# Batch 3's shared expert in pieces among the routed experts, down weights laid out in 4096-byte runs, and two small moves on GpSimd

### What is the reference?

```python
# layer 0
h = bi_wkv(x, side, side, w0, u0, cond)
scores = softmax(h @ gate_w.T); topk_w, topk_i = top_k(scores, 6)
for e in range(64):                    # at most CAP = 64 tokens of each
    y[e] = (silu(buf[e] @ w_gate[e]) * (buf[e] @ w_up[e])) @ w_down[e]   # 512 -> 352 -> 512
shared = silu(h @ sw_gate) * (h @ sw_up) @ sw_down                       # 512 -> 704 -> 512
x = x + combine(y, topk_w) + shared
# layer 1
x = x + ffn(bi_wkv(x, side, side, w1, u1, cond))                         # 512 -> 2048 -> 512
# bi_wkv: den = den_forward + den_backward + exp(min(u + k, 30)), without the doubled own term
#         out = sigmoid(r) * num / max(den, 1e-8) * (0.8 + 0.2 * tf)
```

### Which lines change?

Four things are changed:

1. The shared expert of batch 3 no longer stands between the routing and the first expert. Its six gate and up tiles are computed in groups 1 to 6 of the experts (bank 6 and 7), one tile to a group, cut into three pieces behind the first three experts of the group. Its four down tiles follow in the same way in groups 7 to 10. Its rows go to a tensor of their own in DRAM (`late_rows`), written once after group 10, and are added to batch 3's sum ahead of layer 1's last chunk. The rows of `acc_even` for batch 3 are set to zero at the beginning instead.
2. The first 256 rows of each expert's down weights are laid out on the host so that each partition reads one run of 4096 bytes instead of two of 2048.
3. The last sum of the WKV denominator (`den + eu`) is on GpSimd instead of VectorE.
4. The second gather of a group is issued at its second expert, ahead of GpSimd's WKV sums, instead of at its third.

```diff
-                sp.dma_start(dn_raw[:, s, 0:2 * C].rearrange("p (k c) -> p k c", k=2),
-                             moe_down[e.n][0:2 * P, :].rearrange("(k p) c -> p k c", p=P)).then_inc(dn_in[s], DMA)
-                sp.dma_start(dn_raw[0:I - 2 * P, s, 2 * C:3 * C], moe_down[e.n][2 * P:I, :]).then_inc(dn_in[s], DMA)
+                sp.dma_start(dn_raw[:, s, 0:2 * C], moe_down[e.n]).then_inc(dn_in[s], DMA)
+                sp.dma_start(dn_raw[0:I - 2 * P, s, 2 * C:3 * C], moe_tail[e.n]).then_inc(dn_in[s], DMA)
...
+            sp.wait_ge(S["zero_ready"], 1)
+            for tt in range(TT):
+                sp.dma_start(sum_even[NT - T + tt * P:NT - T + (tt + 1) * P, :], y_sh[:, 0, :]).then_inc(S["acc_init"], DMA)
...
             store_x0(B - 1)
-            for tt in range(TT):
-                store_rows(B - 1, tt)
             load_gu(Expert(0, 4))
...
-            with sp.Fori(1, E // 4 - 1) as i:
+            with sp.Fori(1, LATE_END + 1) as i:
+                expert_group(i)
+            sp.wait_ge(S["late_y_ready"], TT)
+            sp.dma_start(late_rows.rearrange("(t p) c -> p t c", p=P), late_y).then_inc(S["late_sent"], DMA)
+            with sp.Fori(LATE_END + 1, E // 4 - 1) as i:
                 expert_group(i)
...
                 pool.tensor_tensor(den[:, :], den[:, :], den_b[:, :], ALU.add).then_inc(S["den_added"], 1)
+                pool.wait_ge(S["den_added"], unit + 1)
+                pool.tensor_tensor(den[:, :], den[:, :], eu[:, :], ALU.add).then_inc(S["den_ready"], 1)
                 pool.wait_ge(S["scans_done"], unit + 1)
...
-            def step(e, gathers=True, scatters=True):
-                if gathers and e.off % 2 == 0:
-                    gather(e + 4)
-                if scatters:
-                    scatter(e + -2)
...
+                    e = Expert(i, base + off)
+                    if gathers and off < 2:
+                        gather(e + (4 + off))
+                    if not first or off >= 2:
+                        scatter(e + -2)
...
-            shared_h(B - 1, 0)
-            shared_h(B - 1, 1)
             slot_rounds(B - 1, 0, 8)
...
+            def late_h(m, rows=P):
+
+                up = bank[7][:, :] if rows == P else bank[6][SLAST:2 * SLAST, :]
+                dst = h_sh[0:rows, m, :] if isinstance(m, int) else h_sh[0:rows, bass.ds(m, 1), :]
+                vec.wait_ge(S["sh_silu_ready"], (B - 1) * SM + m + 1)
+                V.tensor_tensor(dst, silu_sh[0:rows, :], up, ALU.mult).then_inc(S["late_h_ready"], 1)
...
+            def add_late(half):
+
+                vec.wait_ge(S["xc_in"], DMA)
+                vec.wait_ge(S["xpart_ready"], half + 1)
+                at = slice(half * CH // 2, (half + 1) * CH // 2)
+                V.tensor_tensor(xa[:, at], xa[:, at], xc[:, at], ALU.add).then_inc(S["xsum_ready"], 1)
...
+                if last:
+                    turn_rows(b, 2)
+                    turn_rows(b, 3)
+                    turn_mask(b)
+                    turn_slots()
+                    pe.wait_ge(S["idx_ready"], 1)
+                    tokens(Expert(0, 0), first=True)
+                    return
...
+            def late_gate_up(m, off):
+
+                if off == 0:
+                    pe.wait_ge(S["late_h_ready"], m)
+                for j in ((0, 1), (2,), (3,))[off]:
+                    for side in range(2 if m < SM - 1 else 1):
+                        at = (m * 2 + side) * P
+                        mm = pe.matmul(bank[6 + side][:, :], sgu[:, j, at:at + P], x0[:, j * T:(j + 1) * T],
+                                       start=j == 0, stop=j == NJ - 1)
+                if off == 2:
+                    mm.then_inc(S["sh_gu_done"], 1)
+
+            def late_down(tt, off):
+
+                if off == 0:
+                    pe.wait_ge(S["late_h_ready"], SM)
+                    pe.wait_ge(S["late_y_ready"], tt)
+                for k in ((0, 1, 2), (3, 4), (5,))[off]:
+                    rows = P if k < SM - 1 else SLAST
+                    mm = pe.matmul(bank[7][:, :], h_sh[0:rows, k, tt * P:(tt + 1) * P], sdn[0:rows, k, :],
+                                   start=k == 0, stop=k == SM - 1)
+                if off == 2:
+                    mm.then_inc(S["sh_d_done"], 1)
...
+            for m in range(SM):
+                group(0, base=4 * (1 + m), late=lambda off: late_gate_up(m, off))
+            for tt in range(TT):
+                group(0, base=4 * (1 + SM + tt), late=lambda off: late_down(tt, off))
```

More of the change, by code:

```diff
@@ L48, in fours, with adaln_ffn_kernel @@
         return self.i + self.off // 4
-def adaln_ffn_kernel(nc, x_u, side_u, x_rows, cond, wkv_w, wkv_u, gate_w, moe_gu, moe_down,
+def adaln_ffn_kernel(nc, x_u, side_u, x_rows, cond, wkv_w, wkv_u, gate_w, moe_gu, moe_down, moe_tail,
                      shared_gu, shared_down, ffn_w, ident, expert_iota, pair_expert, token_key,
@@ L61, in adaln_ffn_kernel @@
     XR = C + E
-    I = moe_down.shape[1]
+    I = 2 * P + moe_tail.shape[1]
     GUW = NJ * 2 * I
@@ L76, in adaln_ffn_kernel @@
     acc_odd = nc.dram_tensor("acc_odd", (2 * (NT + CAP), HC), F32, kind="Internal").ap()
+    late_rows = nc.dram_tensor("late_rows", (T, C), F32, kind="Internal").ap()
     sum_even, sum_odd = (a.rearrange("(n h) c -> n (h c)", h=2) for a in (acc_even, acc_odd))
@@ L134, in adaln_ffn_kernel @@
             silu_sh = sb("silu_sh", [P, T], stack=early)
+            x0 = sb("x0", [P, NJ * T], stack=early)
+            sgu = sb("sgu", [P, NJ, SGW], stack=early)
             sdn, h_sh = sb("sdn", [P, SM, C], stack=early), sb("h_sh", [P, SM, T], stack=early)
             y_sh = sb("y_sh", [P, 2, C], stack=early)
+            late_y = sgu[:, 0:TT, 0:C]
         CH = NJ * T
@@ L144, in adaln_ffn_kernel @@
         xa, sig = gu_raw[:, 0:CH], gu_raw[:, CH:2 * CH]
-        xb = wkv_tmp[:, 0:CH]
+        xb, xc = wkv_tmp[:, 0:CH], wkv_tmp[:, CH:2 * CH]
         x1t = [gu_raw[:, n * CH:(n + 1) * CH] for n in (2, 3)]
@@ L160, in adaln_ffn_kernel @@
                      "w_gu_hi_ready w_dn_hi_ready xsum_ready xa_t_done x1t_ready sig_ready x1_ready "
-                     "x1_hi_ready x1_lo_ready out_ready out_sent").split()}
+                     "x1_hi_ready x1_lo_ready out_ready out_sent "
+                     "zero_ready late_h_ready late_y_ready late_sent "
+                     "xc_in xpart_ready").split()}
         def ring(name, n):
@@ L175, in adaln_ffn_kernel @@
         N_CONST = 6
+        LATE_END = SM + TT
         def cut(buf, start, size):
@@ L251, in _ @@
             load_unit(1, 1)
-            sp.dma_start(sum_odd[0:NT, :], x_rows).then_inc(S["acc_odd_in"], DMA)
-            sp.dma_start(sum_odd[NT:NT + CAP, :], x_rows[0:CAP, :]).then_inc(S["dummy_in"], DMA)
-            sp.dma_start(sum_even[NT:NT + CAP, :], x_rows[0:CAP, :]).then_inc(S["dummy_in"], DMA)
+            sp.dma_start(sum_odd[0:NT, :], x_rows).then_inc(S["acc_init"], DMA)
+            sp.dma_start(sum_odd[NT:NT + CAP, :], x_rows[0:CAP, :]).then_inc(S["acc_init"], DMA)
+            sp.dma_start(sum_even[NT:NT + CAP, :], x_rows[0:CAP, :]).then_inc(S["acc_init"], DMA)
+            sp.wait_ge(S["zero_ready"], 1)
+            for tt in range(TT):
+                sp.dma_start(sum_even[NT - T + tt * P:NT - T + (tt + 1) * P, :], y_sh[:, 0, :]).then_inc(S["acc_init"], DMA)
             for off in range(4):
@@ L301, in load_sums @@
                                          "(t p) c -> p t c", p=P)).then_inc(arrived, DMA)
+                if c == B - 1:
+                    sp.wait_ge(S["late_sent"], DMA)
+                    sp.dma_start(xc.rearrange("p (t c) -> p t c", c=C),
+                                 late_rows.rearrange("(t p) c -> p t c", p=P)).then_inc(S["xc_in"], DMA)
             def store_out(c):
@@ L318, in _ @@
             for tt in range(TT):
-                sp.wait_ge(y_sent[tt], B * DMA)
+                sp.wait_ge(y_sent[tt], (B - 1) * DMA)
             sp.wait_ge(S["xrow_sent"], B * DMA)
@@ L346, in numerator @@
                 sums(unit)
+            pool.memset(y_sh[:, 0, :], 0.0).then_inc(S["zero_ready"], 1)
             with pool.Fori(0, B) as b:
@@ L380, in _, with group @@
             for tt in range(TT):
-                pool.wait_ge(y_sent[tt], B * DMA)
-            pool.wait_ge(S["acc_odd_in"], DMA)
-            pool.wait_ge(S["dummy_in"], 2 * DMA)
-            def step(e, gathers=True, scatters=True):
-                if gathers and e.off % 2 == 0:
-                    gather(e + 4)
-                if scatters:
-                    scatter(e + -2)
-            def group(i, unit, base=0, gathers=4, first=False):
-                for off in range(4):
-                    step(Expert(i, base + off), gathers=off < gathers, scatters=not first or off >= 2)
+                pool.wait_ge(y_sent[tt], (B - 1) * DMA)
+            pool.wait_ge(S["acc_init"], (3 + TT) * DMA)
+            def group(i, unit, base=0, gathers=True, first=False):
+                for off in range(4):
```

(109 more changed lines are left out.)

6 lines of the change are left out of this document (2 added, 4 removed).

### What did one profiled run look like?

How to read it: one execution, slowest core, us unless ns; L and a number is a source line. 1 busy time by engine, 2 the same in 40 slices (tenths; PEclk the granted TensorE clock), 3 DMA queues, 4 the chain that set the end, 5 groups by cost and what they waited for, 6 DMA issues and landing times.

```text
span 1361.2 us, 16351 instructions
## 1 busy us (share of the span) xinstructions
PE 1142.4 (84%) x5233; PEld 736.3 (54%) x5233; DVE 788.5 (58%) x1060; ACT 503.8 (37%) x884; POOL 363.1 (27%) x260
## 2 busy tenths in 40 slices
PE   0299979899967885877777739999999999999997
PEld 0243434344433443433333327887888788878886
DVE  8889898974265665566655634445434543454343
ACT  2254544531333433433233324336333633363331
POOL 4523332310264665565545630000000000000000
PEclk9999999999988888889888878999999999999999
DMA  5681201110499999999999964222522253224220
GB/s 173 233 281 40 87 31 46 58 61 23 175 352 350 352 356 355 354 354 353 353 352 353 353 211 155 93 93 85 194 93 92 93 187 105 87 85 146 94 70 31
DMA packets 73394, 250.44 MB, mean 184 GB/s; under 512 B 8048, under 2 KB 16496, under 8 KB 64432
## 3 DMA queue, kind: packets, MB, share of 16 engines
q1 hardware_dynamic: 61584, 232.16, 48.4%
q0 software_dynamic: 11776, 17.83, 5.8%
HBM read 228.47 MB, written 25.95 MB: 187 GB/s over the span
## 4 chain that ended last, share of the span: by engine, by line
PE 47%; DVE 19%; DMA 12%; SPq 9%; issue 6%; ACT 5%; DVEq 0%; POOL 0%; ACTq 0%; POOLq 0%
PE bank L1163 26%; PE bank L1176 11%; DMA xg<-x_rows,gidx_now 5%; SPq L238 4%; DVE wkv_tmp L725 3%; PE bank L1074 3%; SPq L236 2%; PE bank L1046 2%; SPq L230 2%; DVE wkv_tmp L702 2%; PE bank L1121 2%; DVE wkv_tmp L707 2%; DMA acc_even<-y_e,sidx_now 2%; DMA gu_raw<-in_moe_gu 2%; DVE wkv_tmp L706 2%
## 5 line engine op out<-in xcount | busy, mean ns | idle before, releaser
L1095 PE MATMUL bank<-gu_raw,xs 128*64 128x352 f32 x1024 | 187.9, 515 | 47.4 <-DMA gu_raw<-in_moe_gu 30.5
L1163 PE MATMUL bank<-x1f_hi,dn_hi 128*128 128x512 f32 x512 | 201.0, 393 | 5.9 <-DVE x1f_lo L952 3.2
L1163 PE MATMUL bank<-x1f_lo,dn_hi 128*128 128x512 f32 x512 | 200.2, 391 | 0.0
L1163 PE MATMUL bank<-x1f_hi,dn_lo 128*128 128x512 f32 x512 | 200.1, 391 | 0.0
L933 DVE TENSOR_TENSOR gu_raw<-gu_raw,bank 128x512 f32<-128x512 f32 x64 | 44.0, 688 | 218.9 <-ACT gu_raw L602 218.9
L1046 PE MATMUL bank<-x,sgu 128*128 128x512 f32 x352 | 157.4, 604 | 6.4 <-DVE h_sh L777 6.4
L1095 PEld LDWEIGHTS bank<-gu_raw,xs 128*64 128x64 f32 x1024 | 80.7, 153 | 138.1 <-issue 112.9
L602 ACT ACTIVATE gu_raw<-bank 128x512 f32<-128x512 f32 x64 | 38.3, 598 | 265.3 <-PE bank L1163 265.2
L1046 PEld LDWEIGHTS bank<-x,sgu 128*128 128x128 f32 x352 | 66.7, 194 | 88.1 <-issue 76.7
L1121 PE MATMUL bank<-dn_raw,hs 128*64 128x256 f32 (+1 forms) x768 | 108.0, 421 | 5.4 <-DMA dn_raw<-in_moe_down 5.2
L1163 PEld LDWEIGHTS bank<-x1f_hi,dn_hi 128*128 128x128 f32 x512 | 96.8, 189 | 28.6 <-ACT gu_raw L585 5.2
(11 more groups left out here) (121 smaller groups left out, 1718.2 us busy)
## 6 DMA issues: line engine op xcount, KB each, us to landing
gu_raw<-in_moe_gu SPq DMA_DIRECT2D x64, 1408.0 KB, 21.6
dn_raw<-in_ffn_w SPq DMA_DIRECT2D x64, 768.0 KB, 4.3
dn_raw<-in_moe_down SPq DMA_DIRECT2D x64, 512.0 KB, 16.8
dn_raw<-in_moe_down SPq DMA_DIRECT2D x64, 192.0 KB, 19.7
side_sb<-in_side_u SPq DMA_DIRECT2D x32, 256.0 KB, 6.5
x_rows<-xrow SPq DMA_DIRECT2D x4, 1152.0 KB, 5.4
x_sb<-in_x_u SPq DMA_DIRECT2D x16, 256.0 KB, 3.0
acc_even<-y_sh SPq DMA_DIRECT2D x16, 256.0 KB, 2.0
```

Of the source, the lines that this page charges most:

```text
L1095: mm = pe.matmul(moe_bank[s][side * CAP:(side + 1) * CAP, 0:I], xs[:, s4, j, :], gu_raw[:, at:at + I], start=j == 0, stop=j == NJ - 1)
L1163: mm = pe.matmul(dst[:, :], w[:, s, at:at + P], x[c % 2][:, j * T:(j + 1) * T], start=j == 0 and n == 0, stop=j == NJ - 1 and n == 2)
```

### What were the times without the change?

| | |
|---|---|
| Median of 3 runs | 1363.64 us (1357.74 to 1374.26) |
| Profiled execution: time | 1363.1 us |
| Profiled execution: span | 1361.2 us, mean granted TensorE clock 0.947 |
| TensorE busy | 1142.4 us (84%) |
| VectorE busy | 788.5 us (58%) |
| ScalarE busy | 503.8 us (37%) |
| GpSimd busy | 363.1 us (27%) |
| DMA | 250.44 MB in 73394 packets, mean 184 GB/s |

### What did the forecast say?

TensorE's order was taken to bound the stretch from routing to first expert, and DMA the expert groups. 1363.6 - 30 (experts earlier) + 6 (TensorE in groups) + 3 (stored rows) - 1 (other parts) = 1342 us, range 1322 to 1362 us.

### Did it help?

New time over old: 0.9699, so faster.

The changed kernel took 1315.04 us (median of 4 executions, 1314.72 to 1318.82), the kernel before 1360.69 us beside it (median of 4, 1344.56 to 1374.26). The ratio is 0.9699, with a 95% interval of 0.9659 to 0.9738: faster by 3%.

A forecast was written before the change was run, and what follows sets the result against it.

The forecast's parts named there:

- priced at 1 us together: In the groups: longer runs, the extra sum on GpSimd and the earlier gather together give minus 1 us.
- The stretch before the first expert: Between routing and first expert, TensorE's order sets the time; taking the shared expert out gives minus 30 us.
- the routing's transposes 5 us earlier: Mask ready at 303.8 us, transposes at 308.7 behind shared products; without these the routing begins about 5 us earlier.
- the experts 30 us earlier: Experts start near 327 us instead of 357.65, and the slots' reloads move with them: minus 30 us.
- near 327: Start of the first expert's products, in us, instead of 357.65, after indices complete near 320.5 us.
- the 6 to 7 allowed: First gather with the turning of the tokens, estimated at 6 to 7 us, under the loaded median of 8.8 us.
- 9 us were allowed for TensorE's extra work and the stored rows: In ten groups, 0.6 us each for TensorE, plus 6 us; batch 3's 1 MB of rows through full DMA, plus 3 us.
- The strongest way to the other side: TensorE limits ten groups at clock 0.87: 32 us each, 50 us more, 1383 us; slower by over 2% had chance 0.07.
- The earlier gather lies off the limit in the groups: In the DMA-limited expert groups, the earlier second gather was within the minus 1 us for three parts together.
- Longer runs move no fewer bytes: In the groups' full DMA, 4096-byte runs move the same bytes; within the minus 1 us for three parts together.
- The extra sum on GpSimd lies off the limit in the groups: In the DMA-limited expert groups, the denominator sum on GpSimd was within the minus 1 us for three parts together.

### Why the prediction missed

**The main cause.** The kernel fell from 1360.7 to 1315.0 us, where 1342 us (1322 to 1362) was forecast. The main cause is that the shared expert of batch 3 no longer stands between the routing and the first expert, which shortened that stretch from 68.0 to 38.2 us: 29.9 of the 48.3 us between the spans of the two traces. The early stage and the expert groups gave 9.1 us each. With the move alone the kernel took 1344.2 us, because its experts took 10.4 us more. The other three parts, which the prediction priced at 1 us together, brought the remaining 29.1 us, and this is the miss. With 2048-byte runs put back alone the changed kernel took 15.0 us more, with the denominator sum back on VectorE 12.3 us more, with the second gather back behind GpSimd's sums 25.6 us more. These three come to 52.9 us, more than the 29.1 us they bring together. The runs are worth the same with the rest (15.0 us) and without it (14.6 us). It is the sum and the gather that depend on each other: the sum on GpSimd shortens the early stage, but it lengthens the way to a late gather in the groups, and the early gather takes it off that way.

**The stretch before the first expert: right.** The prediction had the routing's transposes 5 us earlier and the experts 30 us earlier. With the move alone, the first expert started at 327.77 us, where "near 327" was said, and the stretch fell by 29.9 us. The time from the mask being ready to the start of its turning went from 4.9 us (303.8 to 308.7) to 0.1 (294.6 to 294.7), and from complete indices to first expert were 6.7 us, within the 6 to 7 allowed.

**What the pieces cost in the groups: about right for the move alone, too much for the change.** 9 us were allowed for TensorE's extra work and the stored rows. With the move alone the experts took 10.4 us more, and TensorE waited 28.8 us for gathered tokens between 345 and 620 us. In the changed kernel these waits are 0.4 us, and the ten groups with pieces take 26.3 us in the mean, no more than the 26.4 us of the kernel before with 4096-byte runs alone, which has no pieces. In the first five of them TensorE is busy all the time at a granted clock of 1.00 (2.4 GHz); before, it was busy 75% at a mean of 0.84 to 0.89. So the busy time of before, 19.7 us in 27, held a slow part that the added work did not have to be laid on top of. The strongest way to the other side, groups of 32 us at a clock of 0.87, did not come. Groups of 29.3 us did, in the kernel with the late gather, at a clock of 0.94 and with 35.4 us of waits for tokens.

**"The earlier gather lies off the limit in the groups": the step that failed most.** This was read from a DMA share of 1.05 in the kernel before, where a wait of TensorE is absorbed by the full DMA: 50.0 us of waits for tokens stood in its groups, and the gather was in its chain with 5% of the span. The prediction did not ask what would become of them once the same change added 7 us of products to a group and a fourth sum to the work that GpSimd does ahead of the gather. With both and a late gather, scatter, sums, gather (8 us to landing), turning and products follow one another in a ring, and the ring sets the time: the ten groups with pieces took 29.3 us at 334 GB/s and a DMA share of 0.98, where the changed kernel has 26.3 us, 363 GB/s and 1.05, and the kernel took 1340.6 us. Behind them, with no pieces, the same kernel kept a share of 1.04. With pieces and the late gather but without the fourth sum, and with the shorter runs, they took 28.3 us at 344 GB/s and 1.03, so the added sum lengthens the ring, and not the pieces alone. Without the sum on GpSimd the early gather is worth about 2 us by estimate, and 16.9 at most: the kernels with the late and the early gather then took 1344.2 and 1327.3 us, and the runs, in which they differ too, gave 14.6 and 15.0 us elsewhere. So the step failed for the change as a whole, and what it had wrong is that it priced the gather and the sum each by itself.

**"Longer runs move no fewer bytes": true, and not what they cost.** The packets on the queue of the weights fit a fixed part of 26.7 ns and 0.0379 ns per byte. Alone in the kernel before, the runs were worth 14.6 us; undone in the changed kernel, 15.0 us. The Trainium skill, in "DMA: Bandwidth & Descriptors", section "Why small descriptors are slow (HBM only)", names a fixed overhead of about 3 cycles per packet and 32 bytes of metadata per operation, and calls joining descriptors worth it only up to 256 bytes each. The measured packets differ: the fixed part is 12% of the time of a packet of 5020 bytes, and going from 2048 to 4096 bytes raised the rate from 354 to 362 GB/s.

**"The extra sum on GpSimd lies off the limit in the groups": the wrong place was looked at.** The sum is also in the 16 units of the early stage, where VectorE was busy 61 us in each 68. It had 14.0 us of such sums there and the stage became 9 us shorter. With the sum back on VectorE alone, the router of batch 3 started at 289.35 us instead of 280.52 and the kernel took 12.3 us more. One such sum took 0.67 us in most units of the kernel before, and 1.76 us beside a sum on GpSimd that took 1.81 us instead of 1.27:

```profile
187.05 1.76 DVE L713 TENSOR_TENSOR wkv_tmp<-wkv_tmp 128x512 f32<-128x512 f32 x1
...
186.46 1.81 POOL L342 TENSOR_TENSOR wkv_tmp<-wkv_tmp 128x512 f32<-128x512 f32 x1
```

The Trainium skill, in "SBUF — State Buffer", section "SBUF: two separate sides", says that a VectorE operation with two SBUF inputs and a GpSimd operation that reads SBUF take turns at a shared pair of ports, which the first to start keeps to its end. The trace agrees in so far as the two were slow together. Waits of 4.0 us and slower neighbours took back part of the 14.0 us.

**Open.** How the 25.6 us of the gather divide between the pieces and the denominator sum on GpSimd is bounded above, but no kernel with the gather alone changed and the sum on VectorE was run. Nor was it tested what the 5.2 us are that the experts take longer with the sum on VectorE.

### What carries over to other kernels?

A full DMA hides waits of other engines; before work is laid into its shadow, list the waits that it hides and ask which of them becomes the limit. Whether one has become the limit shows in the DMA share that falls, and not in the sum of the waits. When a change puts work ahead of a transfer and also moves the transfer, price the two together: each may look worthless or harmful alone. Price every part of a change in every stage in which it runs, the early ones too. In a stage that the DMA limits, count packets as well as bytes.

### What did the runs show of the hardware?

Packets on the queue of the weights took 26.7 ns and 0.0379 ns per byte, in three kernels with means of 2717 to 5020 bytes, and the stage's rate followed: 337, 354 and 362 GB/s for runs of 1024, 2048 and 4096 bytes. TensorE with no gap kept a granted clock of 1.00 over the five groups from 344 to 475 us, while the same kind of group with a fifth to a quarter of it idle had 0.87. With about 7 us more of products in each, the ten groups took 26.3 us in the mean, against 26.4 us in the kernel before with the same 4096-byte runs.
